# Half of the dtu-times-B products of a selective scan move from VectorE to TensorE

**Profiler page.** One profiled execution on the slowest core, in us unless ns is written; L12 is line 12 of the kernel. 1 busy time (PEld: TensorE's weight loads), 2 busy tenths in 40 slices (PEclk: granted clock), 3 DMA queues, 4 the chain that ended last, 5 costly groups with the idle time before them and its releaser, 6 DMA issues.

```text
span 384.9 us, 2928 instructions; the slowest of 8 cores (378.7 to 384.9 us)
## 1 busy us (share of the span) xinstructions
PE 306.0 (79%) x914; PEld 157.9 (41%) x914; DVE 332.8 (86%) x340; ACT 181.2 (47%) x324; POOL 229.4 (60%) x129
## 2 busy tenths in 40 slices
PE   6999797699499985485866869869869759666995
PEld 2788686357477421122322324324224224222341
DVE  4799962867796587799999999999999999998976
ACT  3635837521256575136566436575665345332210
POOL 2397339215500026568879878877977967966640
PEclk9999899899699999889999999999999999978899
DMA  7999999300000767910000000000000000000002
GB/s 193 328 332 297 306 314 354 114 0 2 0 3 0 224 106 255 337 67 0 2 0 0 0 0 1 0 2 0 0 1 0 0 0 2 0 0 0 1 0 109
DMA packets 6337, 32.23 MB, mean 84 GB/s; under 512 B 721, under 2 KB 849, under 8 KB 4274
## 3 DMA queue, kind: packets, MB, share of 16 engines
q1 hardware_dynamic: 6176, 31.92, 26.2%
q10 hardware_dynamic: 146, 0.13, 0.2%
HBM read 30.93 MB, written 1.11 MB: 83 GB/s over the span
## 4 chain that ended last, share of the span: by engine, by line
DVE 35%; PE 24%; issue 17%; DMA 12%; ACT 4%; POOL 4%; SPq 2%; DVEq 0%; ACTq 0%; POOLq 0%
DVE arena L871 15%; DVE arena L820 12%; DMA w_inx<-in_w_inx 5%; DMA arena<-bc_d 5%; PE bankA L374 4%; PE bankA L289 4%; PE bankB L330 4%; PE bankB L486 2%; POOL winx_lo L931 2%; ACT bankA L625 2%; PE bankA L283 2%; PE bankB L469 2%; POOL arena L964 2%; SPq L260 2%; PE bankB L398 2%
## 5 line engine op out<-in xcount | busy, mean ns | idle before, releaser
L964 POOL TENSOR_TENSOR arena<-arena 128x1024 f32<-128x1024 f32 x63 | 150.9, 2395 | 69.4 <-DVE arena L871 44.0
L486 PE MATMUL bankB<-arena,ident 128*128 128x512 f32 x252 | 127.1, 640 | 56.8 <-POOL arena L964 48.3
L871 DVE TENSOR_TENSOR_SCAN arena<-bankA,arena 128x1024 f32<-128x1024 f32 x64 | 146.0, 2282 | 0.1
L625 ACT ACTIVATE bankA<-arena,neg_a 128x511 f32<-128x511 f32 x128 | 83.1, 682 | 114.4 <-DVE arena L871 113.9
L486 PEld LDWEIGHTS bankB<-arena,ident 128*128 128x128 f32 x252 | 46.4, 198 | 135.7 <-POOL arena L964 81.4
L820 DVE TENSOR_TENSOR arena<-bankB,arena 128x1024 f32<-128x1024 f32 x64 | 77.4, 1209 | 6.1 <-DMA arena<-bc_d 5.8
L409 PE MATMUL bankB<-arena,w_inz 128*128 128x512 f32 x64 | 29.0, 596 | 0.7 <-ACT arena L582 0.7
L672 DVE SCALAR_TENSOR_TENSOR arena<-arena 128x1024 f32<-128x1024 f32 x16 | 24.4, 1554 | 0.6 <-DVE arena L703 0.6
L791 DVE SCALAR_TENSOR_TENSOR arena<-bankA,cols,arena 128x511 f32<-128x511 f32 (+2 forms) x24 | 18.0, 748 | 7.2 <-ACT arena L569 6.5
L906 POOL TENSOR_TENSOR rstd<-mv,minus_half 128x1 f32<-128x1 f32 x12 | 7.7, 646 | 26.9 <-DVE mv L661 26.9
L409 PEld LDWEIGHTS bankB<-arena,w_inz 128*128 128x128 f32 x64 | 12.0, 190 | 16.7 <-issue 15.1
(11 more groups left out here) (145 smaller groups left out, 428.5 us busy)
## 6 DMA issues: line engine op xcount, KB each, us to landing
arena<-bc_d SPq DMA_DIRECT2D x14, 512.0 KB, 15.1
arena<-in_w_emb SPq DMA_DIRECT2D x4, 1024.0 KB, 20.8
arena<-in_w_ada SPq DMA_DIRECT2D x4, 1024.0 KB, 30.2
w_inx<-in_w_inx SPq DMA_DIRECT2D x1, 2048.0 KB, 18.9
arena<-in_w_gate SPq DMA_DIRECT2D x1, 2048.0 KB, 7.6
w_inz<-in_w_inz SPq DMA_DIRECT2D x1, 2048.0 KB, 14.8
arena<-in_w_out SPq DMA_DIRECT2D x1, 2048.0 KB, 9.5
arena<-in_x SPq DMA_DIRECT2D x4, 256.0 KB, 5.8
```

The lines of the kernel that those rows point to most:

```text
L486: mm = pe.matmul(ybank, ident[:, :], work[u % WR][:, n, :], start=(k == 0 and n == 0), stop=(u in (LAST - 1, c * UN + UN - 1) and n == NU ...
L625: e = act.activation(dA[u % len(dA)][:, n, 1:T], dt[:, c % DTS, 1:T], ACT.Exp, scale=neg_a[:, s:s + 1])
L871: dve.tensor_tensor_scan(w, dA[u % len(dA)].rearrange("p n t -> p (n t)"), w, 0.0, ALU.mult, ALU.add).then_inc(S["scanned"], 1)
L964: pool.tensor_tensor(work[u % WR], work[u % WR], c_bc[:, NU * k:NU * (k + 1), :], ALU.mult).then_inc(S["hc_done"], 1)
```

**Starting point.**

- Time, median of 3: 396.19 us (396.15 to 396.4)
- Span of the profiled execution, slowest core: 384.9 us (cores 378.7 to 384.9)
- Busy in the span: VectorE (DVE): 332.8 us, 86%
- Busy: TensorE (PE) / GpSimd (POOL) / ScalarE (ACT): 306.0 / 229.4 / 181.2 us
- VectorE busy, 220 to 340 us: 39.9 of every 40 us
- Granted TensorE clock, 180 to 340 us: 1.00
- GpSimd's 128x512 multiplies and adds from 155 us on: 21, of 1.27 us each

**Task.**

```python
xt = silu(conv4(in_x(xn)))                     # u, DI channels
dt_r, B, C = split(u @ x_proj_w.T)             # 64, 16, 16
dt = softplus(dt_r @ dt_proj_w.T + dt_proj_b)
A = -exp(A_log)
def step(h, inp):                              # over T
    dA = exp(dt_t[:, :, None] * A)
    h = h * dA + (dt_t * u_t)[:, :, None] * B_t[:, None, :]
    y = einsum('bdn,bn->bd', h, C_t)
y = (y + u * D_param) * silu(z)
out = x + gate * (y @ out_proj_w.T)
```

**Modification.** Of the eight units of a channel tile, four (k = 1, 3, 5, 7) get their product from TensorE. For that dtu is also made in SBUF (by GpSimd from the second tile on), transposed in four 128 x 128 blocks, and copied to SBUF by ScalarE; B is transposed once, and GpSimd makes, once, four tensors of diagonal blocks diag(B_t), 1024 elements per partition each. Block of dtuT times diagonal block gives dtu * B, channels on partitions, in PSUM. The four products that stay on VectorE are written to PSUM too, into a ring of two in bankA. The decays move from PSUM to a ring of three in SBUF; the work buffers go from 8 to 5, and take the scan's output only. The state sums become 128 x 128 transposes that accumulate in PSUM (all but the last channel tile's), so y lies time on partitions; ScalarE copies it out and TensorE turns it back. TensorE sums a unit three units late, and its long jobs are issued in halves between the units.

```diff
-    WR = 8
+    WR = 5
+    RING_A, RING_B = 3, 2
+    TURNED = (1, 3, 5, 7)
+    LAG = 3
...
-        dA = [bankA[:, 0:NU, :], bankA[:, NU:2 * NU, :]]
+        inputs = [bankA[:, 0:NU, :], bankA[:, NU:2 * NU, :]]
...
+            def turned_times_b(u):
+                c, p = u // UN, TURNED.index(u % UN)
+                pe.wait_ge(*is_evacuated(f"T{c}"))
+                pe.wait_ge(S["diag_made"], p + 1)
+                pe.wait_ge(S["scanned"], u - RING_B + 1)
+                for t in range(TT):
+                    for n in range(NU):
+                        mm = pe.matmul(inputs[u % RING_B][:, n, t * P:(t + 1) * P], dtuT[:, c % 2, t * P:(t + 1) * P], b_diag[p][:, t, n, :], start=True, stop=True)
+                mm.then_inc(S["turned_done"], 1)
+
+            def reduce(u):
...
+                pe.wait_ge(S["hc_done"], u + 1)
+                for n in range(NU):
+                    if c < CT - 1:
+                        for t in range(TT):
+                            mm = pe.matmul(ybank[:, t * P:(t + 1) * P], work[u % WR][:, n, t * P:(t + 1) * P], ident[:, :], is_transpose=True,
+                                           start=(k == 0 and n == 0 and t == 0), stop=(k == UN - 1 and n == NU - 1 and t == TT - 1))
+                    else:
+                        mm = pe.matmul(ybank, ident[:, :], work[u % WR][:, n, :], start=(k == 0 and n == 0), stop=(u == LAST - 1 and n == NU - 1))
+                mm.then_inc(S["reduced"], 1)
...
             for c in range(CT):
                 for k in range(UN):
                     u = c * UN + k
-                    if u < LAST:
-                        pe.wait_ge(S["hc_done"], u + 1)
-                        for n in range(NU):
-                            mm = pe.matmul(ybank, ident[:, :], work[u % WR][:, n, :],
-                                           start=(k == 0 and n == 0), stop=(u in (LAST - 1, c * UN + UN - 1) and n == NU - 1))
-                        mm.then_inc(S["reduced"], 1)
+                    if u < LAST and not on_dve(u + 1):
+                        turned_times_b(u + 1)
+                    if u >= LAG:
+                        reduce(u - LAG)
+                    if k // 2 < len(LONG[c]):
+                        name = LONG[c][k // 2]
+                        half = products(name) // 2
+                        run(name, range(half * (k % 2), half * (k % 2 + 1)))
...
+                    if on_dve(u):
+                        dve.wait_ge(S["bx_done"], dve_products(u))
+                    else:
+                        dve.wait_ge(S["turned_done"], turned_products(u))
                     dve.wait_ge(S["a_ready"], u + 1)
-                    dve.tensor_tensor_scan(w, dA[u % len(dA)].rearrange("p n t -> p (n t)"), w, 0.0, ALU.mult, ALU.add).then_inc(S["scanned"], 1)
+                    if u >= WR:
+                        dve.wait_ge(S["reduced"], u - WR + 1)
+                    flat = lambda a: a.rearrange("p n t -> p (n t)")
+                    dve.tensor_tensor_scan(flat(work[u % WR]), flat(dA[u % RING_A]), flat(inputs[u % RING_B]), 0.0, ALU.mult, ALU.add).then_inc(S["scanned"], 1)
...
+            for p, k in enumerate(TURNED):
+                eye = ident[:, :].rearrange("p (a b t) -> p a b t", a=1, b=1).to_broadcast([P, TT, NU, P])
+                rows_of_b = b_turned[:, :].rearrange("p (t n a) -> p t n a", t=TT, a=1)[:, :, NU * k:NU * (k + 1), :].to_broadcast([P, TT, NU, P])
+                pool.tensor_tensor(b_diag[p], eye, rows_of_b, ALU.mult).then_inc(S["diag_made"], 1)
...
+            def copy_dtu(c):
+                pool.wait_ge(S["dt_done"], c + 1)
+                pool.wait_ge(*is_filled(f"T{c - 1}"))
+                if c == 1:
+                    pool.wait_ge(S["bx_done"], FIRST_B)
+                pool.tensor_tensor(dtu_sb, dt[:, c % DTS, :], uy[:, c, :], ALU.mult).then_inc(S["dtu_copied"], 1)
```

More of the change, by code:

```diff
@@ L35, in build @@
     GN = N // NG
-    WR = 8
+    WR = 5
+    RING_A, RING_B = 3, 2
     DTS = 3
+    TURNED = (1, 3, 5, 7)
+    ON_DVE = tuple(k for k in range(UN) if k not in TURNED)
+    ND, NP_ = len(ON_DVE), len(TURNED)
+    LAG = 3
     assert (TT, DT, CT, XP) == (4, 4, 8, 96)
@@ L73, in build @@
         soft = sb("soft", 128)
+        decay_1 = sb("decay_1", NU * T)
+        b_turned = sb("b_turned", TT * N)
         nkmax, ksum, rksum = soft[:, 0:4], soft[:, 4:8], soft[:, 8:12]
@@ L111, in build @@
         w_out = tiled(place("w_emb", CT * D), CT)
[L112 to L115, removed]
+        w_dt = place("w_emb", DI, CT * D)[0:R]
+        W2 = CT * D + DI
+        w_xp = tiled(place("w_emb", CT * XP, W2), CT)
+        dtuT = tiled(place("w_emb", 2 * T, W2), 2)
+        assert W2 + 2 * T + 2 * NU * T <= 2 * DT * C
+        dA = [tiled(a, NU) for a in (place("w_emb", NU * T, W2 + 2 * T), decay_1[:, :], place("w_emb", NU * T, W2 + 2 * T + NU * T))]
         wq_hi = tiled(part("wq_hi", WD, "w_inx"), DT)
@@ L123, in build @@
         xnT_lo = tiled(part("xnT_lo", TD, "w_gate"), DT)
-        b_bc, c_bc = tiled(place("w_ada", N * T), N), tiled(place("wk", N * T), N)
+        b_bc, c_bc = tiled(place("w_ada", ND * NU * T), ND * NU), tiled(place("wk", N * T), N)
+        b_diag = [place("w_ada", TT * NU * P, ND * NU * T + p * TT * NU * P).rearrange("p (b n t) -> p b n t", b=TT, n=NU) for p in range(NP_)]
         uy = tiled(place("xn", CT * T), CT)
-        work = [tiled(a, NU) for a in [place("w_gate", NU * T, w * NU * T) for w in range(5)]
-                + [place("bq", NU * T), place("w_emb", NU * T, W2), place("w_emb", NU * T, W2 + NU * T)]]
-        assert len(work) == WR
+        work = [tiled(place("w_gate", NU * T, w * NU * T), NU) for w in range(WR)]
+        yT_sb, dtu_sb = place("bq", T), place("bv", T)
         dt, xd = tiled(place("ekT", DTS * T), DTS), place("att", T)
@@ L135, in build @@
         bankB = ctx.enter_context(nc.psum_tensor("bankB", [P, 4, 512], F32))
-        dA = [bankA[:, 0:NU, :], bankA[:, NU:2 * NU, :]]
-        first_b = [bankA[:, n, :] for n in range(2 * NU)]
+        inputs = [bankA[:, 0:NU, :], bankA[:, NU:2 * NU, :]]
+        FIRST_B = 2 if 1 in ON_DVE else 1
+        first_b = [bankA[:, n, :] for n in range(FIRST_B * NU)]
         ybank, gate_bank, dtu = bankB[:, 0, :], bankB[:, 1, :], bankB[:, 1, :]
@@ L165, in build, with short @@
         filled, evacuated = [S["filled0"], S["filled1"]], [S["evacuated0"], S["evacuated1"]]
[L170 to L173, removed]
+        FIRST = ["P", "Z0", "T0", "Z1", "D1"]
+        LONG = [[], ["Z2"], ["Z3"], ["Z4", "Z5"], ["Z6", "Z7"], ["A0", "A1"], ["A2", "A3"], ["M2", "M3"]]
+        Y_AT, T_AT, D_AT, LAST_O = 4, 6, 7, ["B0", "B1"]
+        def short(c):
+            return ([f"Y{c - 1}"] if c else []) + ([f"T{c + 1}"] if c + 1 < CT else []) + ([f"D{c + 2}"] if c + 2 < CT else [])
+        number = {n: k for k, n in enumerate(FIRST + [n for c in range(CT) for n in LONG[c] + short(c)] + LAST_O)}
         HALF, MIDDLE = 4, 6
@@ L178, in products, with on_dve, dve_products, turned_products @@
         def products(name):
-            return {"P": CT, "Z": DT, "D": 1, "A": HALF, "M": MIDDLE - HALF}[name[0]]
+            return {"P": CT, "Z": DT, "D": 1, "T": 1, "Y": 1, "A": HALF, "M": MIDDLE - HALF}[name[0]]
+        def on_dve(u):
+            return u % UN in ON_DVE
+        def dve_products(u):
+            return u // UN * ND + sum(k <= u % UN for k in ON_DVE)
+        def turned_products(u):
+            return u // UN * NP_ + sum(k <= u % UN for k in TURNED)
         def bank_of(name):
@@ L201, in build @@
         SOFTPLUS_AT, ADD_DT_AT = 2, 3
[L202 to L206, removed]
+        EVACUATE_Z_AT, ADD_O_AT = (4, 6), (3, 5)
+        EVACUATE_T_AT, EVACUATE_Y_AT = 1, 4
+        FINISH_AT, GATE_Y_AT = [6] * (CT - 2) + [5], [7] * (CT - 2) + [5]
+        FOLD_AT, COPY_DTU_AT = 1, 4
+        LATE_O_AT = (6, 7)
         LAST = CT * UN - 1
@@ L257, in _ @@
             bc_rows = d["bc_d"].rearrange("n t -> (n t)").rearrange("(a m) -> a m", a=1)
-            for part, g in [pg for g in range(2, NG) for pg in (("C", g - 2), ("B", g))] + [("C", NG - 2), ("C", NG - 1)]:
-                bc, first, s = (b_bc, 0, b_in) if part == "B" else (c_bc, N, c_in)
-                sp_.dma_start(bc[:, g * GN:(g + 1) * GN, :],
+            later = [k for k in ON_DVE if k >= FIRST_B]
+            for part, g in ([pg for i, k in enumerate(later) for pg in (("C", i), ("B", k))] + [("C", g) for g in range(len(later), NG)]
+                            + [("B", k) for k in range(FIRST_B)]):
+                bc, to, first, s = (b_bc, ON_DVE.index(g), 0, b_in) if part == "B" else (c_bc, g, N, c_in)
+                sp_.dma_start(bc[:, to * GN:(to + 1) * GN, :],
                               bc_rows[:, (first + g * GN) * T:(first + (g + 1) * GN) * T].to_broadcast([P, GN * T])).then_inc(s[g], 16)
@@ L401, in run @@
                         mm = pe.matmul(out, w_dt[:, c * P:(c + 1) * P], xd[0:R, :], **ends)
+                    elif name[0] == "T":
```

(91 more changed lines are left out.)

60 lines of the change are left out of this document (24 added, 36 removed).

**Outcome.** New time over old: 0.9881, so faster.

The changed kernel takes 391.77 us (median of 20 runs, 387.76 to 401.28), the kernel before 395.35 us in its 20 runs beside it (391.24 to 397.1). The ratio is 0.9881, with a 95% interval of 0.9851 to 0.9912: faster by 4.7 us, a fifth of the 24 us forecast. The medians take in all runs; the ratio leaves out runs in which one die was disturbed.

A forecast was written before the change was run, and what follows sets the result against it. VectorE was taken to bound the kernel from the second channel tile on. Seven tiles at 25.5 us instead of 29.0 save 24.5 us, the end adds 1: 396.2 - 24.5 + 1 is about 372 us, range 360 to 384.

The forecast's parts named there:

- From the second channel tile on VectorE bounds the kernel: it is busy nearly all the time: Tiles from the second on: VectorE sets the pace, 2.28 us a scan and 1.21 us a product, 29.0 us a tile.
- The change takes four of the eight products of a tile off VectorE, 4 x 1.21 = 4.8 us: VectorE in each later tile: four products fewer save 4.8 us, so that it needs 24.2 us a tile.
- TensorE pays 0.14 us for a transpose and 0.12 us for a 128-column product: TensorE in each tile: 64 transposes and 32 products make 12.8 us, with about 5 us of other jobs.
- has room in 24 us: TensorE in each tile: its 12.8 us and about 5 us of other jobs fit into 24 us.
- I allow 1 to 1.5 us a tile for such waits: Seven later tiles: waits around turned products and sums cost 1 to 1.5 us each, giving 25.5 us a tile.
- The end is the same but for late sums, about 1 us more: End of the kernel: unchanged except for late sums, which add about 1 us.
- GpSimd then matters as much: GpSimd in each later tile: eight multiplies of 2.40 us and four jobs of 1.27 us make 24.2 us, like VectorE.
- The first tile, called even: First tile: GpSimd first makes four diagonal tensors, 9.6 us, while fewer B rows are waited for; no net change.
- The way to the other side that was named: Turned products 1.3 us late in 32 units, plus idle first tile, end at about 400 us; slower given 0.04.

**Why the prediction was wrong in size and right in direction.**

Forecast: 372 us (360 to 384) from 24.5 us saved in the last seven channel tiles; the sum itself, 396.2 - 24.5 + 1, is 372.7. Measured: 391.8 us against 395.4 us, ratio 0.9881. The main cause is the price of the turned product (dtu times B, made by TensorE) on TensorE, paid twice: in the steady tiles it holds up the scans, in the last tile it lengthens the chain of TensorE's work that ends the kernel. A second cause is that a product removed from VectorE is worth less than its row, 0.92 us and not 1.21.

- **"From the second channel tile on VectorE bounds the kernel: it is busy nearly all the time".** Right for the kernel before: 201.0 of 203.0 us between the second tile's dtu and the last scan.
- **"The change takes four of the eight products of a tile off VectorE, 4 x 1.21 = 4.8 us".** The mechanism was right, the term mis-sized: 33.9 us in seven tiles, where VectorE's busy time fell by 26.4 us. Two units took 6.62 us and take 5.70: 0.92 us a product removed. Instructions of one engine overlap, so a row's length overstates what removal brings, and the remaining products, written to a PSUM ring of two, wait for the scan just ahead of them (they start 2.36 us after its start, not 2.20). That is 8 us of the miss.
- **"TensorE pays 0.14 us for a transpose and 0.12 us for a 128-column product" and "has room in 24 us".** This step failed. The row it was read from, 32 instructions in 3.8 us, counts two instructions for each fp32 product, and so does the row of the old sums. Eight products of 128 columns took 1.78 us of TensorE on the chain, 0.22 us each. The Trainium skill, page "FP8 and Floating Point Precision", section "TensorE Precision Notes", has true fp32 take four passes through the array; an estimate by it, 4 x 128 columns at 2.4 GHz, is 0.21 us a product, and the trace agrees with 0.22. By the rows a tile's work on TensorE is 8 x 0.87 us of sums, 4 x 1.78 us of turned products and about 8.7 us of jobs (6.9 for two long ones, the rest for the dt projection and two turns), some 23 us, not the 18 us of the forecast, in tiles that were to take 25.5.
- **"I allow 1 to 1.5 us a tile for such waits".** Too small. VectorE waited 14.6 us for TensorE in the last seven tiles, 2.1 us a tile, where it had waited 1.7 us in all. TensorE in turn waited some 20 us for scans in the same tiles: each product may start only when the scan two units back has freed its slot. With half of each turned product left out, the tiles took 6.5 us less; with the same amount taken from the sums, only 2.4. At the tile starts TensorE ran dry, its granted clock fell (to 0.54 in the stretch that was looked at), and the first product of six tiles of seven took 2.3 to 3.7 us instead of 1.95. With one job moved ahead of the product there, the clock stayed up and the seven tiles took 186.9 us instead of 193.3, with no work removed.
- **"The end is the same but for late sums, about 1 us more".** This failed too. Last tile and end together took 45.3 us before and 52.6 to 53.7 us after. From the last turned product to the last sum TensorE works without a gap, on the core shown 17.8 us, of which 3.1 us are a low clock behind a wait for a scan. With the last tile's four products alone put back on VectorE the two took 45.4 us, and the kernel 387.96 us against 395.60 us before (ratio 0.9799). So the four products cost 7 us there. Bringing the sums forward instead moved three fifths of the time gained at the end into the last tile.
- **"GpSimd then matters as much".** Partly right: with its product by C halved the tiles took 7.4 us less. One way is shown. VectorE's dtu reads both operands from SBUF and ends only behind a running multiply of GpSimd: a tile's dtu took 0.67 us in the kernel before, 1.0 to 1.1 us in the changed one, 0.7 us with the product by C halved, and 2.0 to 2.1 us where VectorE's waits for TensorE were mostly gone. That is why 11 us fewer waits, with half of each turned product left out, brought only 6.5 us. Why VectorE's waits for the turned product also fall when GpSimd has less to do is open.
- **The first tile, called even.** It was 3.2 us shorter, its start 1 to 2 us longer. Most of it is work: VectorE was busy 4.6 us less in it; its waits for rows of B fell by 1 to 2 us, and waits of 2 us for the turned product came in.

The account against the forecast of -23.5 us: 8 us too much claimed from VectorE, 5 to 9 us more waits in the tiles than allowed (14.6 us, and 3.1 of others, less 1.7 before, against 7 to 10.5), 5 to 6 us more at the end, some 2 us given back by start and first tile. That leaves -2 to -7; the medians of the stages behind the unchanged first 130 us add up to -2.4 and -3.1 in the two executions of the changed kernel, the measured ratio gives -4.7 us. The way to the other side that was named, a turned product late by 1.3 us in 32 units, is what happened at a fifth of its size (7.9 us).

**What to carry to other kernels.**

Work moved from a bound engine to one with idle time is paid at the receiving engine's price for that very instruction and in its order: count instructions a result (an fp32 product was two rows here), and ask what the receiving engine waits for just before and what waits behind it. Price a removed instruction by the distance between starts in the timeline, not by its row. When an engine is freed, look at what it will then meet: here the dtu on VectorE and the multiply on GpSimd fell together once the waits between them were gone. Treat the last pass by itself: where the other engine already carries the end, leave the work where it was. Before two profiled spans are compared, compare a stretch that the change does not touch.

**What the runs showed of the hardware.**

- With 24 us of work taken from TensorE its granted clock over the last seven tiles fell from 0.92 to 0.95 to some 0.89 (0.81 to 0.91 over the cores), and it was busy only 17 us less.
- A VectorE instruction with both operands in SBUF, 0.68 us alone, took up to 4.33 us beside GpSimd multiplies, and ended 0.56 us after the second of them. Products and scans, with one operand in PSUM, kept their 1.23 and 2.27 us.
- Transposes ran at the full clock. Eight took 0.87 us on the chain where 1.00 was granted, and 1.50 and 1.71 us in the two slowest cases. The Trainium skill, page "TensorE: Matmul & The Clock Gate", section "Part 4: PE-mode transpose", says that the full clock does not engage for transpose mode; here it held through stretches in which transposes were nearly half of the instructions, and for such a mix the measurement decides; no stretch held transposes alone.
- Cores of one chip did the same unchanged 130 us in 128 to 141 us, with a granted clock of 0.94 or 0.74 between 60 and 90 us on the two cores shown. In one series of runs the mean clocks of both kernels had both levels; in another no core of the kernel before was above 0.903. What sets the level was not found.
